# Weighing both head groups of a batch in one phase of the next batch, with quantized weights kept in DRAM meanwhile

**Profiler page.** One profiled execution on the slowest core, in us unless ns is written; L12 is line 12 of the kernel. 1 busy time (PEld: TensorE's weight loads), 2 busy tenths in 40 slices (PEclk: granted clock), 3 DMA queues, 4 the chain that ended last, 5 costly groups with the idle time before them and its releaser, 6 DMA issues. The chain is left out here.

```text
span 1381.0 us, 35067 instructions
## 1 busy us (share of the span) xinstructions
PE 1237.6 (90%) x12294; PEld 1040.4 (75%) x12294; DVE 970.1 (70%) x1995; ACT 785.2 (57%) x1435; POOL 634.7 (46%) x580
## 2 busy tenths in 40 slices
PE   5999999999999689439998899999999999777788
PEld 4788888888888458339985788888888888446455
DVE  5777777777777576457516777777777777578896
ACT  3677777777776211114544577777777777224121
POOL 3656656656654214032332556656656655325000
PEclk9999999999999785559998999999999999887999
DMA  7786776776765120444637686776776765100000
GB/s 214 200 215 177 180 207 175 186 201 175 190 164 137 45 54 3 143 137 151 221 108 219 163 215 178 181 206 176 183 203 176 188 169 131 36 0 3 0 8 24
DMA packets 106725, 198.33 MB, mean 144 GB/s; under 512 B 43661, under 2 KB 63790, under 8 KB 106640
## 3 DMA queue, kind: packets, MB, share of 16 engines
q1 hardware_dynamic: 105104, 193.32, 52.7%
q0 software_dynamic: 1536, 3.88, 0.8%
HBM read 88.26 MB, written 10.62 MB: 72 GB/s over the span
## 5 line engine op out<-in xcount | busy, mean ns | idle before, releaser
L893 POOL TENSOR_SCALAR cross_prob<-cross_prob,cross_inverse 128x1024 f32<-128x1024 f32 x256 | 287.6, 1123 | 335.8 <-DVE cross_inverse L627 335.8
L824 ACT ACTIVATE cross_prob<-cross_negated,cross_negmax 128x1024 f32<-128x1024 f32 x256 | 295.0, 1152 | 136.8 <-DVE cross_negmax L619 136.4
L619 DVE CUSTOM_DVE_ANT_0 cross_negated<-cross_scores,cross_bias 128x1024 f32<-128x1024 f32 x256 | 313.5, 1225 | 28.5 <-PE cross_scores L493 9.9
L506 PE MATMUL cross_turn<-ident,cross_prob 128*128 128x128 f32 x2048 | 268.9, 274 | 8.7 <-ACT cross_probT L833 4.7
L506 PEld LDWEIGHTS cross_turn<-ident,cross_prob 128*128 128x128 f32 x2048 | 239.3, 141 | 49.0 <-POOL cross_prob L893 7.8
L833 ACT COPY cross_probT<-cross_turn 128x512 f32<-128x512 f32 x256 | 149.4, 584 | 64.2 <-PE cross_turn L506 63.2
L635 DVE COPY cross_probT<-cross_turn 128x512 f32<-128x512 f32 x256 | 175.5, 685 | 0.0
L493 PE MATMUL cross_scores<-cross_keys,cross_qbd 96*128 96x512 f32 x512 | 171.0, 415 | 2.7 <-POOL cross_qbd L885 2.7
L873 POOL TENSOR_TENSOR cross_ctx_lo<-cross_raw,cross_ctx_hi 128x512 fp32r<-128x512 f32 x120 | 154.7, 1291 | 12.8 <-DVE cross_probT L695 8.3
L436 PE MATMUL cross_out<-cross_wv_hi,cross_ctx_lo 128*128 128x256 f32 x488 | 148.0, 303 | 0.0
L438 PE MATMUL cross_out<-cross_wv_hi,cross_ctx_hi 128*128 128x256 f32 x488 | 137.9, 283 | 0.0
(11 more groups left out here) (283 smaller groups left out, 2121.3 us busy)
## 6 DMA issues: line engine op xcount, KB each, us to landing
cross_keys<-cross_key_hi SPq DMA_DIRECT2D x512, 128.0 KB, 2.3
cross_raw<-in_ctxT SPq DMA_DIRECT2D x32, 1024.0 KB, 5.5
cross_keys<-cross_key_lo SPq DMA_DIRECT2D x256, 128.0 KB, 2.4
cross_bias<-bias_rows SPq DMA_DIRECT2D x32, 512.0 KB, 3.7
up_sb<-in_moe_w SPq DMA_DIRECT2D x8, 1024.0 KB, 9.1
down_sb<-in_moe_w SPq DMA_DIRECT2D x8, 1024.0 KB, 11.8
cross_stacked_q<-q_rows SPq DMA_DIRECT2D x90, 64.0 KB, 2.0
q_rows<-cross_negated SPq DMA_DIRECT2D x8, 256.0 KB, 2.3
```

The source lines that it names most:

```text
L506: last = pe.transpose(ps_t[part][:, k * P:(k + 1) * P], prob[n % 2][:, kt * P:(kt + 1) * P], ident)
L619: dve.tensor_tensor_reduce(negated[n % 2], ps_s[n % 2][:, :], bias_sb[par][:, :], -1.0, 3.0e38, ALU.add, ALU.min, negmax[:, n % 2:n % 2 + ...
L824: act.activation(prob[n % 2][:, :], negated[n % 2], ACT.Exp, bias=negmax[:, n % 2:n % 2 + 1], scale=-1.0, accum_out=total[:, n % 2:n % 2 + ...
L893: pool.tensor_scalar(prob[n % 2][:, :], prob[n % 2][:, :], inverse[:, n % 2:n % 2 + 1], 1.0, ALU.mult, ALU.mult).then_inc(prob_ready, 1)
```

**Starting point.**

| | before |
|---|---|
| median of 3 runs | 1383.9 us (1383.46 to 1386.98) |
| profiled execution, its span | 1382.8 us, 1381.0 us |
| busy over the span: PE, DVE, ACT, POOL | 1237.6, 970.1, 785.2, 634.7 us |
| stretch 201.77 to 227.93 (one batch): PE, DVE, ACT, POOL busy | 26.16, 19.71, 20.27, 16.02 of 26.16 us |
| the same stretch: DMA share, granted clock | 0.73, 1.00 |
| weighing matmuls (L522), both loops | 125.5 us in 4096 |

**Task.**

```python
x = x + _L0_xattn_ref(_layernorm(x, axis=-1), ctx_1024, mask_BxS2_bf0, ...)   # 16 heads of 16
x = x + _L0_attn_ref(...)
x = x + _L0_ffn_ref(...)                                                     # experts
x = x + _L1_xattn_ref(_layernorm(x, axis=-1), ctx_1024, fside_BxS2_0, mask_BxS2_bk0, ...)
x = x + _L1_attn_ref(...)
x = x + _L1_ffn_ref(...)                                                     # FP4, gated
# in a cross attention
q, k, v = tgt @ Wq + bq, mem @ Wk + bk, mem @ Wv + bv
attn = softmax(q @ k.T * scale + bias)
out = (attn @ v) @ out_w + out_b
```

**Patch.** Group 0 and group 1 of a batch are weighed one after the other in step 1 of the next batch, after that batch's third scores, which move ahead of them. Only in the last batch group 0 is still weighed in step 5. The probabilities of group 1 go to a spare buffer, which is the memory of the quantized gate weights. In the second cross attention those weights are stored to DRAM first and loaded again in the block after the loop. The output takes of both groups stand together, with a half buffer for each. Stores of queries have a semaphore each. The clearing blocks are gone and the clears run on GpSimd in the blocks that follow; half of the result loads moves from the experts' block to the second cross attention.

```diff
+def clear_semaphores(nc, pool):
+    used = sorted(set(nc.free_semaphores) & set(nc.released_uncleared_semaphores))
+    first = 0
+    for i in range(1, len(used) + 1):
+        if i == len(used) or used[i] != used[i - 1] + 1:
+            pool.sem_clear(range(used[first], used[i - 1] + 1))
+            first = i
...
-        probT = sb("probT", [P, PAIRS // G, KT_TILES, P])
+        probT = sb("probT", [P, 4, KT_TILES, P])
+        turned_probs = [probT[:, j, :, :] for j in range(4)]
+        turned_probs += [spare[:, j * KT_TILES * P:(j + 1) * KT_TILES * P].rearrange("p (k q) -> p k q", k=KT_TILES) for j in range(4)]
-        half = sb("half", [P, S])
+        half = sb("half", [P, G, S])
...
+            if taken is not None:
+                for j in range(NT // 4, NT // 2):
+                    first.load_taken(sp, taken["results"], j, taken["loaded"][j])
             load_bias(0, 0)
...
             first_queries(1)
+            if taken is not None:
+                sp.dma_start(taken["kept_rows"], spare).then_inc(taken["kept"], 16)
             sp.wait_ge(lo_done, 8)
             load_ctx(2)
...
                 if g == 0:
-                    pe.wait_ge(value_copied, 4 * b + (4 if in_last(b, 1) else 6))
-                elif not in_last(b, 1):
-                    pe.wait_ge(value_copied, 4 * b + 8)
-                if not (is_first(b) and g == 0):
-                    pe.wait_ge(out_copied, 2 * b + g)
+                    pe.wait_ge(value_copied, 4 * b + (4 if in_last(b, 1) else 8))
+                    if not is_first(b):
+                        pe.wait_ge(out_copied, 2 * b)
+                elif in_last(b, 1):
+                    pe.wait_ge(out_copied, 2 * b + 1)
...
-                            last = pe.matmul(ps_o[32 * j:32 * j + 32, 0:P],
+                            last = pe.matmul(ps_o[32 * j:32 * j + 32, g * P:(g + 1) * P],
                                              value[par][:, kt, g * P + 32 * j:g * P + 32 * j + 32],
-                                             probT[:, j, kt, :], start=(kt == 0), stop=(kt == KT_TILES - 1))
+                                             turned_probs[4 * g + j][:, kt, :], start=(kt == 0), stop=(kt == KT_TILES - 1))
...
             def body(b, par):
                 for n in range(8):
-                    scores(b, par, n)
+                    if n != 2 or is_first(b):
+                        scores(b, par, n)
...
-                    if n == 5:
+                    if n == 5 and in_last(b, 1):
                         weigh(b, par, 0)
                     if n == 1 and not is_first(b):
-                        weigh(b - 1, 1 - par, 1)
+                        scores(b, par, 2)
+                        for g in range(G):
+                            weigh(b - 1, 1 - par, g)
...
+                if taken is not None and is_first(b) and n == 4:
+                    dve.wait_ge(taken["kept"], 16)
+                dve.tensor_copy(turned_probs[n][:, 4:8, :], ps_t[1][:, :].rearrange("p (k q) -> p k q", k=4)
...
-                    if n == 6:
+                    if n == 6 and in_last(b, 1):
                         copy_out(b, 0)
+                        join_half(b, 0)
                     if n == 2 and not is_first(b):
-                        copy_out(b - 1, 1)
+                        for g in range(G):
+                            copy_out(b - 1, g)
+                        for g in range(G):
+                            join_half(b - 1, g)
...
+                if taken is not None and is_first(b) and n == 4:
+                    act.wait_ge(taken["kept"], 16)
+                act.copy(turned_probs[n][:, 0:4, :], ps_t[0][:, :].rearrange("p (k q) -> p k q", k=4)
...
-def project_block(nc, tag, aT, w, x, moments, loads, loaded):
+def project_block(nc, tag, aT, w, x, moments, loads, loaded, later):
...
+            for out, in_, restored in later:
+                sp.dma_start(out, in_).then_inc(restored, 16)
...
-            for j in range(NT // 2):
-                for k in range(2):
-                    sp.dma_start(first.home[k][:, 2 * j:2 * j + 2, :],
-                                 results.rearrange("(k j i p) d -> k j p i d", k=2, i=2, p=P)[k, j]).then_inc(taken_loaded[j], 16)
+            for j in range(NT // 4):
+                first.load_taken(sp, results, j, taken_loaded[j])
...
-def recycle_semaphores(nc):
...
+        spare, kept_rows = gated_weights[:, 0:4 * S2], dram("kept_rows", [P, 4 * S2])
```

More of the change, by code:

```diff
@@ L163, in load_queries, with load_taken @@
             sp.dma_start(t[:, :], self.w[k]).then_inc(self.rows_loaded, 16)
+    def load_taken(self, sp, results, j, loaded):
+        for k in range(2):
+            sp.dma_start(self.home[k][:, 2 * j:2 * j + 2, :],
+                         results.rearrange("(k j i p) d -> k j p i d", k=2, i=2, p=P)[k, j]).then_inc(loaded, 16)
     def load_out(self, sp):
@@ L194, in rest_of_context, with cross_block @@
                            ).then_inc(self.lo_done, 1)
-def cross_block(nc, tag, first, bias_rows, q_rows, x, half_mask, ident, oT, moments_out, start=None, taken=None):
+def cross_block(nc, tag, first, bias_rows, q_rows, x, half_mask, ident, oT, moments_out, spare, start=None, taken=None):
     with ExitStack() as ctx:
@@ L235, in cross_block @@
         first_q_stored, first_q_loaded = ([sem(f"first_q_{n}{g}") for g in range(G)] for n in ("stored", "loaded"))
-        q_stored, stacked_q_loaded = sem("q_stored"), sem("stacked_q_loaded")
+        q_stored, stacked_q_loaded = [sem(f"q_stored{n}") for n in range(2 * G)], sem("stacked_q_loaded")
         added, seen = sem("added"), sem("seen")
@@ L345, in store_queries @@
                 sp.wait_ge(q_step, 3 * n + 3)
-                sp.dma_start(q_rows[0, g * P:(g + 1) * P, at], q_hi(g, c)).then_inc(stored, 16)
-                sp.dma_start(q_rows[1, g * P:(g + 1) * P, at], q_lo(g, c)).then_inc(stored, 16)
+                sp.dma_start(q_rows[0, g * P:(g + 1) * P, at], q_hi(g, c)).then_inc(stored[0], 16)
+                sp.dma_start(q_rows[1, g * P:(g + 1) * P, at], q_lo(g, c)).then_inc(stored[1], 16)
             def first_queries(g):
@@ L383, in _ @@
                 first_keys(n)
-            store_queries(0, first_q_stored[0])
+            store_queries(0, [first_q_stored[0]] * 2)
             first_keys(ahead)
             first_queries(0)
-            store_queries(1, first_q_stored[1])
+            store_queries(1, [first_q_stored[1]] * 2)
             first_keys(ahead + 1)
             first_queries(1)
+            if taken is not None:
+                sp.dma_start(taken["kept_rows"], spare).then_inc(taken["kept"], 16)
             sp.wait_ge(lo_done, 8)
@@ L393, in _ @@
             load_queries(1)
+            store_queries(2, q_stored[0:2])
+            first_keys(4 if taken is None else 5)
             if taken is not None:
-                first_keys(5)
                 first_keys(6)
[L397 to L400, removed]
+            store_queries(3, q_stored[2:4])
             for n in range(5 if taken is None else 7, PAIRS):
@@ L403, in _ @@
             first.load_out(sp)
-            sp.wait_ge(q_stored, 32 * (len(q_jobs) - G))
+            for stored in q_stored:
+                sp.wait_ge(stored, 16)
             def next_keys(b, g):
@@ L431, in _ @@
             batches(sp, body)
+            if taken is not None:
+                sp.wait_ge(taken["kept"], 16)
             sp.wait_ge(first.wo_loaded, 16)
@@ L468, in project_value @@
                     pe.wait_ge(value_copied, 4 * b + piece)
-                    if piece == 2:
-                        pe.wait_ge(out_copied, 2 * b - 1)
                     if piece == 0:
@@ L632, in copy_turn, with join_half @@
                 dve.wait_ge(turn_ready, 2 * s + 2)
-                if j == 0 and not (is_first(b) and g == 0):
-                    dve.wait_ge(pv_done, 2 * b + g)
-                dve.tensor_copy(probT[:, j, 4:8, :], ps_t[1][:, :].rearrange("p (k q) -> p k q", k=4)
+                if j == 0 and not is_first(b):
+                    dve.wait_ge(pv_done, 2 * b + g - 1)
+                if taken is not None and is_first(b) and n == 4:
+                    dve.wait_ge(taken["kept"], 16)
+                dve.tensor_copy(turned_probs[n][:, 4:8, :], ps_t[1][:, :].rearrange("p (k q) -> p k q", k=4)
                                 ).then_inc(turn_copied_v, 1)
             def copy_out(b, g):
-                dve.wait_ge(pv_done, 2 * b + g + 1)
-                dve.tensor_scalar(half[:, :], ps_o[:, 0:S], half_mask[:, 0:1], bv[:, g:g + 1],
+                dve.wait_ge(pv_done, 2 * b + (g + 1 if in_last(b, 1) else G))
+                dve.tensor_scalar(half[:, g, :], ps_o[:, g * P:g * P + S], half_mask[:, 0:1], bv[:, g:g + 1],
                                   ALU.mult, ALU.add).then_inc(half_ready, 1)
+            def join_half(b, g):
                 dve.wait_ge(half_ready, 2 * b + g + 1)
-                dve.scalar_tensor_tensor(out=oT[:, g, bass.ds(b * S, S)], in0=ps_o[:, S:2 * S],
```

(46 more changed lines are left out.)

**Estimate beforehand.** TensorE was taken to bound the steady cross loop. From 1383.9 us, less 5.6 for weighing switches, 3.5 for clearing blocks and 1 for result loads, plus 3 for the store, gave 1376.8 us, range 1369 to 1384.

**After the run.** The kernel now needs 0.55% more time.

The change makes the kernel slower: 1391.24 us median (1390.81 to 1393.8) against 1383.9, a ratio of 1.0055 with a 95% interval of 1.0041 to 1.0068. That is outside the forecast range and on its other side.

A forecast was written before the change was run, and what follows sets the result against it.

The forecast's parts named there:

- TensorE sets the pace: it is busy without a gap: Steady cross loop: TensorE bounds the time; the change removes none of its matmuls, only switches between kinds of work.
- Two groups in one phase save 0.19 us a batch, 5.6 us in all: Cross loops: one weighing phase fewer per batch, 0.19 us beyond its matmuls, 30 times, all on the path: 5.6 us.
- The strongest way to the other side: VectorE takes both outputs before the third maximum; maxima and exponentials fall behind TensorE, 0.4 us a batch (12 us): 1391.
- a stall of 6 us for the store: Second loop's first batch, slower case: the store of quantized weights stalls 6 us, where the main sum charged 3.
- The clearing blocks, 0.6 us each: Six blocks that only clear semaphores go, estimated at 0.6 us each of 0.94 us read at one: 3.5 us saved.
- +3 for the store: Second loop's first batch: 2 MB weight store of about 11 us before context and key loads, mostly hidden, charged 3 us.
- -4.5 for blocks and loads: Six clearing blocks gone, 3.5 us, and half of the result loads moved behind the experts' block end, about 1 us.

**Why the prediction was wrong.**

The prediction expected 1376.8 us (1369 to 1384); the change took 1391.2, against 1383.9 before.

**The main cause.** The softmax chain (maximum on VectorE, exponentials on ScalarE, reciprocal on VectorE, next maximum) takes 2.92 us a step, while TensorE needs 2.74 to 2.77 us for a step without a weighing. The chain falls 0.15 to 0.18 us behind in each step and makes it good while TensorE weighs. Before the change it was held up twice in a batch, by 1.41 and 1.14 us (weighing steps of 4.33 and 4.06 us). Eight steps of 2.92, these two and 0.27 us elsewhere add up to TensorE's 26.2, and 0.72 and 0.44 us of it were waits for TensorE: that was the chain's slack. After the change it is held up once, by about 3.6 us: 8 x 2.92 + 3.6 + 0.27 is 27.2, and TensorE waits for the chain, about 0.9 us in the last three steps ahead of the doubled phase. Of the 3.6 us, 2.65 are again a wait for TensorE, but for a phase that starts late because of the chain. That is 1 us in each steady batch, some 10 us in each loop. With 512 of 1,024 columns in the softmax and nothing else changed, the batch of the changed kernel took 26.23 us and the kernel 1361.9 us; the same halving in the kernel before left its batch at 26.2. With the two old weighing phases alone put back into the changed kernel, their scores and takes of output with them, the batch took 26.2 us and the kernel 1374.9 us.

**"TensorE sets the pace: it is busy without a gap", so a TensorE saving is a saving.** This is the step that failed. It was true of the loop before, as the halved softmax showed, but the change took the pace from TensorE: the chain set a batch of 27.2 us. The trace before the change already showed maxima 2.92 us apart where TensorE's steps were 2.74 to 2.77.

**Two groups in one phase save 0.19 us a batch, 5.6 us in all.** The sum counted on less changing between kinds of matmuls. That did become cheaper: without the value projection's later start, a batch saves about 0.44 us (2 x 0.19 for the changes and 2 x 1.89 for the weighings before, against 0.09 and 3.63 now). But the value projection then starts 0.44 us later behind its turn (1.23 us against 0.79), since VectorE must empty the bank that it writes, and no scores stand between weighing and turn any more. With the halved softmax in both, the batch took 26.23 us after the change and 26.2 before. So even with the chain out of the way the step was worth nothing in the steady batches. The Trainium skill, "TensorEngine Tiling (Array Packing)", section "Key Properties", says that changing the tiling mode drains the engine. The trace agrees that there is a price: in the kernel before, 0.09 us ahead of the weighing and 0.10 behind it.

**The strongest way to the other side** was named: VectorE takes both outputs behind the doubled phase, ahead of the third maximum, and the chain falls behind; 1391 us. That is what happened, but that its number was met is luck: it took 0.4 us a batch and a stall of 6 us for the store, and measured were 1 us a batch and gains elsewhere. Slower got a chance of 0.08, and the sum has no term for it. And the order on VectorE is only part of it: with the third maximum moved ahead of the outputs, the batch took 26.6 to 26.7 us and the kernel 1378.7. The exponentials then stood on ScalarE behind a turned copy, and the fourth maximum waited for scores that TensorE issues behind the weighing. The Trainium skill, "PSUM — Partial Sum Buffer", section "Engine vs sequencer instructions", calls the queues of ScalarE, VectorE and GpSimd strict FIFO. The trace agrees: the third maximum had its scores at about 231.1 us and started at 235.81, behind a take of output that waited 2.65 us.

**The clearing blocks, 0.6 us each.** Right where it was read: at the end of the first loop it is 0.94 us from VectorE's last instruction to TensorE's first with the block, and 0.33 without. The other five were not read.

**The rest together, +3 for the store, -4.5 for blocks and loads.** Too cautious: together they were forecast to earn 1.5 us, and with the old weighing phases put back all other parts of the change earned 9.6. The 2 MB store landed in 7.5 us, not 11. The prediction left out the stores of the queries, which got a semaphore each and another place in the order of issue: in the second loop's first batch a stall of TensorE behind them fell from 3.29 to 1.18 us (by which of the two is not shown), while its wait for the load of the queries grew from 0.68 to 1.96. What the store to DRAM and the moved loads, forecast to cost 3 us and to earn 1 us, do by themselves is not shown.

**What to carry to other kernels.**

An engine at 100% can have a chain through two other engines close behind it, whose occupancy looks harmless (VectorE 19.7 and ScalarE 20.3 of 26.2 us): measure the distance between two runs of the same step of that chain, and compare it with the busy engine's step. Here the chain's step was the longer one (2.92 us against 2.74 to 2.77), and it recovered in the long phases of the busy engine. Joining two of these into one saved switches, but VectorE's queue then stood still for 2.65 us at a stretch where it had stood for 0.44 to 0.72. Before moving work, follow what stands behind it in each queue, not only its data.

**What was not expected of the hardware.**

Halving the softmax in the changed kernel left ScalarE waiting far more for the context loads (75.9 us against 29.3) in a kernel that was 29 us faster: here a wait that grew cost nothing, as ScalarE did not set the pace. And TensorE's busy time did not show its waiting: in a batch of 27.21 us it counts as busy for 26.98, though three of its steps are longer by about 0.9 us in all.
